# Three changes of order in a two-layer mixture-of-experts kernel: a routing search, a shared unit, and the first routed rows

### What is the reference?

```python
# layer 0: x = x + ffn0(x @ W_b.T + bias), W_b = sum_g y[b, g] * weight[g] * mask
probs = softmax(h @ router_w.T)                    # 8 experts
topk_vals, topk_idx = top_k(probs, 2)
topk_w = topk_vals / (topk_vals.sum(-1) + 1e-06)
out0 = sum over the two of (h @ expert_weights[e] + probs[e]) * topk_w
# layer 1: x = x + ffn1(x @ W_base.T + b_base + 2 * lora(x, w_b))
swiglu(x, wg, wu, wd) = (silu(x @ wg) * (x @ wu)) @ wd      # inner width 352
out1 = sum over 2 shared experts of swiglu(h, ...)
     + sum over the best 2 of 8 of w[e] * swiglu(h, expert e)
```

### What was edited?

The second search of the first batch's routing moves ahead of the low half of the third batch's activations on VectorE. In the shared experts, a function maps the unit's number to its batch and part, on all three engines; for the second batch the parts run in the order 0, 5, 1, 2, 3, 4. The rows of the first two routed tiles are turned ahead of the third quarter of the second batch's down projection, where they were turned ahead of the fourth.

```diff
--- before.py
+++ after.py
@@ -337,6 +337,10 @@
 
             return xs[:, c * TPB:(c + 1) * TPB, hl].rearrange("p t k n -> p k t n")
 
+        def unit(i):
+
+            return i // ST, (0, ST - 1, *range(1, ST - 1))[i % ST] if i // ST == 1 else i % ST
+
         def side(i):
 
 
@@ -679,7 +683,7 @@
                     nc.scalar.activation(y, y, ACT.Copy, scale=(W1, W2)[k][:, t:t + 1]).then_inc(sm["s_scaled"], 1)
 
             def shared_act(i):
-                c, f, p = i // ST, i % ST, side(i)
+                (c, f), p = unit(i), side(i)
                 M = SR[f]
                 gate = bank[2 * p][0:P] if f < ST - 1 else bank[2 * p][REST:2 * REST]
                 if i == 0:
@@ -849,8 +853,8 @@
             dve.wait_ge(sm["s_xhi3"], 1)
             nc.vector.tensor_tensor(x16[3][:, LO], x_in[3], x16[3][:, HI], ALU.subtract).then_inc(sm["s_xlo3"], 1)
             largest(PARTS[0])
+            second(PARTS[0])
             h_lo(0, 2)
-            second(PARTS[0])
             shares0(0, PARTS[0])
 
             def tr_lo(m):
@@ -1368,7 +1372,7 @@
                 for part in parts:
                     pe.wait_ge(sm["s_alo"], c * ST + part[-1] + 1)
                     for q in range(TPB):
-                        if c == 1 and q == TPB - 1:
+                        if c == 1 and q == TPB - 2:
                             first_rows(0)
                             first_rows(1)
                         if part[0] == 0:
```

### What does the profiler show before the change?

How to read it: one execution, slowest core, us unless ns; L and a number is a source line. 1 busy time by engine, 2 the same in 40 slices (tenths; PEclk the granted TensorE clock), 3 DMA queues, 4 the chain that set the end, 5 groups by cost and what they waited for, 6 DMA issues and landing times.

```text
span 350.1 us, 8026 instructions
## 1 busy us (share of the span) xinstructions
PE 343.4 (98%) x2744; PEld 215.8 (62%) x2745; DVE 239.2 (68%) x608; ACT 174.8 (50%) x299; POOL 157.2 (45%) x264
## 2 busy tenths in 40 slices
PE   8999999999999999999999999999999999999996
PEld 4445444455455454566467777777777777776655
DVE  1689998997767745889887555555555565535696
ACT  1389457756756747535541343333333333424493
POOL 4087487548448434009022455555555555422000
PEclk9999999999999999999999999999999999999999
DMA  7976224353353320100005334544454453112953
GB/s 274 415 306 221 80 81 130 111 195 106 94 186 103 108 96 18 42 20 1 2 16 174 128 124 157 187 135 157 150 173 160 133 156 121 62 47 70 348 214 120
DMA packets 20505, 47.42 MB, mean 135 GB/s; under 512 B 2432, under 2 KB 11392, under 8 KB 20480
## 3 DMA queue, kind: packets, MB, share of 16 engines
q1 hardware_dynamic: 17024, 37.65, 30.2%
q0 software_dynamic: 3456, 9.44, 8.6%
HBM read 29.25 MB, written 8.91 MB: 109 GB/s over the span
## 4 chain that ended last, share of the span: by engine, by line
PE 83%; DVE 10%; ACT 3%; issue 2%; DMA 1%; DVEq 0%; ACTq 0%
PE bank L1198 58%; PE bank L1209 7%; PE bank L1385 6%; PE bank L1495 4%; DVE x L897 3%; PE bank L1462 2%; PE bank L1224 2%; DMA rows<-token_store,row_in 1%; ACT w1s L679 1%; DVE hs L755 1%; PE bank L1312 1%; PE bank L1214 1%; PE bank L1301 1%; ACT sil L690 1%; DVE x L1071 1%
## 5 line engine op out<-in xcount | busy, mean ns | idle before, releaser
L1198 PE MATMUL bank<-w0s,hs 128*128 128x512 f16 x384 | 86.5, 380 | 1.3 <-DVE x L897 1.2
L523 POOL TENSOR_TENSOR w1s<-piece,w1s 128x170 f16<-128x170 f32 x128 | 60.9, 514 | 40.8 <-ACT piece L621 40.8
L1198 PEld LDWEIGHTS bank<-w0s,hs 128*128 128x128 f16 x384 | 37.0, 98 | 43.1 <-DVE x L897 1.8
L897 DVE SCALAR_TENSOR_TENSOR x<-bank,coef,x 128x256 f32<-128x256 f32 x128 | 54.3, 475 | 13.4 <-PE bank L1198 13.2
L1198 PE MATMUL bank<-hs,w1s 128*128 128x512 f16 x264 | 59.3, 379 | 0.1
L538 POOL DMA_INDIRECT rows<-token_store,row_in x36 | 35.2, 977 | 47.6 <-PE bank L1462 27.5
L1198 PE MATMUL bank<-w1s,rT 128*128 x336 | 54.7, 313 | 0.0
L544 POOL DMA_INDIRECT results<-yb,row_out x36 | 35.5, 986 | 35.5 <-ACT yb L728 35.5
L722 ACT ACTIVATE ract<-prod 128x352 f16<-128x352 f32 x36 | 17.9, 497 | 53.5 <-DVE prod L1170 43.6
L1198 PEld LDWEIGHTS bank<-hs,w1s 128*128 128x128 f16 x264 | 25.3, 98 | 28.8 <-DVE prod L1084 0.6
L1198 PEld LDWEIGHTS bank<-w1s,rT 128*128 128x128 f16 x336 | 31.6, 98 | 14.6 <-issue 0.2
(11 more groups left out here) (191 smaller groups left out, 504.9 us busy)
## 6 DMA issues: line engine op xcount, KB each, us to landing
piece<-w SPq DMA_DIRECT2D x16, 680.0 KB, 4.0
xrow<-w1s SPq DMA_DIRECT2D x8, 704.0 KB, 3.6
xrow<-w1s SPq DMA_DIRECT2D x8, 384.0 KB, 3.0
w1s<-results SPq DMA_DIRECT2D x6, 512.0 KB, 9.2
x<-wc SPq DMA_DIRECT2D x4, 512.0 KB, 4.9
w1s<-xT SPq DMA_DIRECT2D x4, 512.0 KB, 10.1
w1s<-w SPq DMA_DIRECT2D x4, 512.0 KB, 9.5
x<-x SPq DMA_DIRECT2D x4, 512.0 KB, 9.6
```

The source lines that it names most:

```text
L523: ins = nc.gpsimd.tensor_tensor(w1s[:, LO, at], piece[:, i % 2, part], w1s[:, HI, at], ALU.subtract)
L897: nc.vector.scalar_tensor_tensor(x1[:, t], bank[(n + a) % 4][:, h * D:(h + 1) * D], coef[:, t, e:e + 1], x1[:, t], ALU.mult, ALU.add).then ...
L1198: mm = nc.tensor.matmul(out_ap, l, r, start=(i == 0), stop=(i == len(terms) - 1))
```

### How long did it take before?

| | |
|---|---|
| time, median of 3 runs | 352.29 us (351.91 to 352.46) |
| the profiled execution's own time | 351.79 us |
| its span | 350.1 us |
| TensorE (PE) busy | 343.4 us, 98% |
| VectorE (DVE) busy | 239.2 us, 68% |
| ScalarE (ACT) busy | 174.8 us, 50% |
| GpSimd (POOL) busy | 157.2 us, 45% |
| granted TensorE clock | 1.000 |
| chain that ended last | PE 83%, DVE 10%, ACT 3%, issue 2%, DMA 1% |

### What did the forecast say?

The prediction took TensorE to bound the kernel, busy 343.4 of 350.1 us. Its terms, 0.8 - 0.5 + 0.7 = 1.0 us off 352.3, gave 351.3 us, range 350.3 to 352.2.

### What happened to the run time?

About level: a run takes 0.20% less time than it did.

| | before | after |
|---|---|---|
| time, median of 16 runs each | 352.10 us | 351.34 us (350.70 to 352.01) |
| ratio, with its 95% interval | | 0.9980 (0.9972 to 0.9988) |
| profiled execution, its own time / span | 351.79 / 350.1 us | 351.39 / 349.7 us |
| PE / DVE busy | 343.4 / 239.2 us | 343.6 / 239.6 us |
| granted TensorE clock | 1.000 | 1.000 |

The account below looks back on a forecast made before the run.

Parts of the forecast that it names:

- The search: Early routing: second search fills VectorE's 0.87 us idle before the third batch's split; later VectorE and TensorE work sooner, gain 0.8 us.
- The low half that now ends at 27.4 us: Third batch's activation split: ends later, about 27.1 us, but its first reader, the second expert pair, begins about 27.9 us.
- The new order of the second batch's units: Shared units: short unit ahead of the first down projection makes unit 10 wait for unit 8's product; cost 0.5 us.
- a stall at unit 10: Shared units: TensorE reaches unit 10 at about 164.7 us and stands about 0.8 us, unit 8's product ending at 165.4.
- The bubbles around the short unit's old place: Shared units: small bubbles around the old short unit, about 0.2 us, vanish.
- the stretch ahead of the first down projection: Shared units: six matmuls (1.3 us) move ahead of the first down projection, leaving the stretch behind it that much shorter.
- The early turning of the first rows: First rows turned about 1.85 us sooner release the third tile's fetch sooner; TensorE waits 0.73 us for it; gain 0.7 us.
- The half on the first two tiles: First rows: second fetch, issued at 182.16 us, lands near 185.1, just fitting the earlier turning at 185.2.
- a fetch issued sooner lands sooner by as much: Third tile: earlier turning releases its fetch sooner, against today's TensorE wait of 0.73 us; counted as 0.7 us gained.
- its risk: Strongest slower way: third tile's fetch beside large weight copies lands no sooner; with other losses the time is 353.1 us.

### Why was the prediction right in its total and wrong in two terms?

The time was forecast at 351.3 us and came out at 351.34; the forecast was a gain of 1.0 us, and 0.76 us was measured (0.70 by the ratio, interval 0.42 to 0.99). The main cause of the gain is the second search of the first batch's routing, moved into time in which VectorE stood idle: the idle 0.87 us ahead of the third batch's low half is gone, TensorE's wait for VectorE's additions at 44 us fell from 1.20 to 0.30 us, and with this part alone the kernel's ratio to before is 0.9979 (0.9969 to 0.9988), 0.74 us.

- The search, forecast at 0.8 us. Right, 0.90 us in TensorE's rows. VectorE had no further idle time between that point and the wait at 44 us, so a gap filled at 24 us was worth its full length 20 us later. The low half that now ends at 27.4 us did no harm, as forecast: TensorE's expert matmuls ran on without a wait until 42 us.
- The new order of the second batch's units, forecast to cost 0.5 us. The sign and the mechanism were right, the sum was not: alone it costs 0.74 us (ratio 1.0021, 1.0012 to 1.0030), and the same 0.74 us in TensorE's stages whether the other parts are there or not. Six matmuls, 1.3 us, were taken away ahead of a product that VectorE can't give sooner, and that became a stall at unit 10, forecast at 0.8 us. By TensorE's starts it is 0.8 us (5.18 us of matmuls, and unit 10 starts after 6.00), of which the view records 0.65 as a wait. The bubbles around the short unit's old place, forecast at 0.2 us, were one of 0.28 us, and it did vanish. Two things went wrong. The forecast's own terms, 0.8 less 0.2, give 0.6 and not 0.5. And the step that failed is the stretch ahead of the first down projection, taken as six matmuls shorter and nothing else: it became shorter by 1.09 us and not by 1.3. About 0.2 us was lost there, a term that the prediction put at nothing. The projection needs the low half of the sixth unit, which ended 1.17 us ahead of it before and ends 0.06 us ahead of it after (151.01 for 151.07), with 1.3 us of matmuls taken out in between; no run moved that low half alone. With 8 lane marks (VectorE's work for the routed tokens' slots) moved off its path to unit 8's product, the new order kept its place and the wait at unit 10 went; 0.71 us came back in that stage. That this wait is VectorE's backlog is thus shown.
- The early turning of the first rows, forecast at 0.7 us. This was wrong in size. The half on the first two tiles held: their rows were in time, and the turning didn't wait. The step that failed is that a fetch issued sooner lands sooner by as much; the prediction had named the opposite as its risk, the fetch beside the large copies landing no sooner, but put nothing for it into the sum. It was issued 2.24 us sooner, and the third tile was turned 0.53 us sooner, of which 0.39 us was a lead from earlier stages; TensorE still waited 0.43 us. The remaining 0.14 us is a wait shortened by 0.31 us, less 0.17 us lost ahead of the first routed tile's matmuls, which the prediction didn't have. Alone this part measured 0.25 us (ratio 0.9993, 0.9983 to 1.0004), against a forecast of 0.7. The fetch ran beside two large copies of weights, the first issued 1.0 us ahead of it. With these copies held until the rows were there, the rows landed 3.0 us after the fetch began instead of 6.1, and no wait was left. The Trainium skill, on the page DMA: Bandwidth & Descriptors, section Issuing engines are not separate DMA queues, says that transfers issued from different engines run on the same 16 DMA engines and interleave. These traces agree that the sync engine's copies hold up GpSimd's fetch (6.1 us beside them, 3.0 us without); how the two interleave they don't show.

That the total came out so close is in part luck. By the forecast's own terms with the measured sizes, 0.90 - 0.74 and 0.25 for the turning give 0.4 us, just under the timed interval of 0.42 to 0.99. The profiled pair gives less: from the first layer-0 turning to the third tile's turning it is 149.63 us before and 149.33 us after, 0.30 us. The forecast also started from 352.3 us, where the kernel before measured 352.10. The three parts timed alone sum to 0.7 - 0.7 + 0.25, also less than the 0.70 to 0.76 of the full change; their intervals are each 0.3 to 0.4 us wide on either side, so whether the parts help one another stays open. The spread of the third tile's landing (TensorE waited 0 to 0.7 us for it in these profiles) and that of the kernel's start (0.9 us) are candidates, but single profiles can't show their means.

With the search and the early turning, and the units in their old order, the kernel measured 0.9972 (0.9958 to 0.9987). Its interval overlaps that of the full change (0.9972 to 0.9988); that the new order is a loss, hidden by the other two parts, rests on the run with the order alone and on the stages.

### What carries over to other kernels?

Ask of an engine without idle time behind a gap what could run in the gap: here 0.87 us filled at 24 us was worth 0.90 us at the next place where the other engine waited, 20 us on. Before taking work out from ahead of a wait that just doesn't show, look at how late its releaser ends: here the slack was 0.6 us (165.4 for 166.0 us), and 1.3 us of work was taken away. Look at every wait behind the place that the work leaves: at the first down projection the slack was 1.17 us, and 0.2 us was lost there as well. Here a fetch issued 2.24 us sooner landed only 0.5 us sooner, behind two large copies issued just ahead of it; count from the copies' issue as well as from its own.

### What did the runs show of the hardware that was not expected?

The landing of the third tile's rows follows the copies and not its own fetch. In all seven kernels in which the two copies run beside the fetch, the rows' landing is recorded about 0.3 us behind that of the second copy: at 191.7 and 192.1 us before, at 191.2 and 191.6 in the full change, at 190.5 and 190.8 with the turning alone. Yet the fetch was issued 1.96 us behind the second copy in the kernel before and 0.11 us behind it in the full change. With the copies held, the rows landed at about 189.0 us (186.03 and 3.0), before either copy was issued (189.75). The traces give the moment at which a landing is signalled; whether the rows' data were there sooner they don't show.

How long the copies take differs between executions. From the issue of the first copy to the third tile's turning it was 7.25 us before (184.87 to 192.12), 7.11 us in the full change (184.48 to 191.59), 7.10 with the search alone (183.54 to 190.64), 7.05 with the order alone (185.89 to 192.94), and 7.10 with the marks moved (184.32 to 191.42). In two executions it was less: 6.89 us with the old order (184.45 to 191.34) and at most 6.51 us with the turning alone. Why it differs was not tried.

TensorE's weight loads for the first routed tile began after a short gap that no semaphore explains. In the full change, and with the copies held:

```profile
189.20 1.60 PEld L1202 LDWEIGHTS bank<-w1s,rT 128*128 128x128 f16 x12 [0.36 <-issue]
```

```profile
189.42 1.70 PEld L1203 LDWEIGHTS bank<-w1s,rT 128*128 128x128 f16 x12
```

It was 0.19 to 0.20 us where the rows are turned late and 0.35 to 0.36 us where they are turned early with the copies beside it, and none with the copies held. It goes with the 0.17 us that the early turning lost ahead of the first routed tile's matmuls. What it waits for stays open.
